# Attention in two layers: TensorE's batch loop of the second layer written out

## The diff under test

TensorE's program for the second layer is no loop on the engine any more. Python's loop writes the eight batches one after another, with b a plain number, so that every wait has a constant. The loops of the other engines, TensorE's loop in the first layer, and all matmuls, their operands and their order stay.

```diff
         pe.wait_ge(setup_done, 1)
-        with pe.Fori(0, B) as b:
+        for b in range(B):
             for half in range(HALVES):
                 queries_keys(b, half)
             pe.wait_ge(setup_done, 1 + KC)
```

## What the kernel has to compute

```python
# layer 1: b = 8, c = 512, n = 1024, query and key width 64
q = jnp.einsum('dc,bcn->bnd', Wq, xf) + bq
k = jnp.einsum('dc,bcn->bdn', Wk, xf) + bk[:, None]
scores = jnp.einsum('bnd,bdm->bnm', q, k)
atten = jax.nn.softmax(scores, axis=-1)
v = jnp.einsum('dc,bcn->bdn', Wv, xf) + bv[:, None]
res = jnp.einsum('bcj,bij->bci', v, atten)
out = res.reshape(b, c, h, w) * gamma + x
```

## Where the time went without the edit

| | us |
|---|---|
| time, median of 3 runs | 2584.06 (2583.71 to 2585.12) |
| profiled execution, its own time | 2586.49 |
| its span | 2584.7 |
| PE (TensorE matmuls) busy | 2533.7 (98%) |
| PE share of the chain that ended last | 91% |
| second layer, from its first matmul to the end | 1874.9 to 2584.7 |

### Profiler output for the unedited kernel

How to read it: one execution, slowest core, us unless ns; L and a number is a source line. 1 busy time by engine, 2 the same in 40 slices (tenths; PEclk the granted TensorE clock), 3 DMA queues, 4 the chain that set the end, 5 groups by cost and what they waited for, 6 DMA issues and landing times.

```text
span 2584.7 us, 40268 instructions
## 1 busy us (share of the span) xinstructions
PE 2533.7 (98%) x14080; PEld 1824.8 (71%) x14080; DVE 1756.0 (68%) x3115; ACT 975.6 (38%) x1222; POOL 1060.5 (41%) x445
## 2 busy tenths in 40 slices
PE   6999999999999999999999999999999999999998
PEld 4666765775676667658666766766687888888887
DVE  6698479658847975884697488568574466556555
ACT  2353155235414522541353155135442234224322
POOL 0496089229806931990595099149600000000000
PEclk9999999999999999999999999999999999999999
DMA  3663555275445526634563554365532312231222
GB/s 134 192 151 90 171 143 121 91 213 126 108 152 149 136 91 192 146 84 150 157 143 111 175 132 103 114 184 127 150 101 69 110 61 77 81 106 61 77 85 81
DMA packets 149249, 319.52 MB, mean 124 GB/s; under 512 B 22992, under 2 KB 23632, under 8 KB 149072
## 3 DMA queue, kind: packets, MB, share of 16 engines
q1 hardware_dynamic: 146512, 317.09, 43.1%
q10 hardware_dynamic: 2560, 0.26, 0.1%
HBM read 176.50 MB, written 100.66 MB: 107 GB/s over the span
## 4 chain that ended last, share of the span: by engine, by line
PE 91%; DMA 4%; DVE 2%; SPq 1%; issue 1%; ACT 0%; DVEq 0%; ACTq 0%
PE ps L764 17%; PE ps L710 16%; PE ps L678 14%; PE ps L1211 14%; PE ps L785 7%; PE ps L773 6%; PE ps L701 6%; PE ps L1162 4%; PE ps L1171 2%; PE ps L1183 2%; DMA l_k_ll<-l_k_ll 2%; PE ps L755 1%; PE ps L1153 1%; DMA q_hi_rows<-q_hi_scratch 1%; DMA k_lo_scratch<-pt 1%
## 5 line engine op out<-in xcount | busy, mean ns | idle before, releaser
L333 POOL TENSOR_TENSOR acc<-acc,pt 128x1024 f32<-128x1024 f32 x368 | 883.0, 2399 | 28.9
L532 DVE TENSOR_REDUCE half_max<-ps 128x1 f32<-128x512 f32 x1024 | 655.8, 686 | 145.4 <-PE ps L701 144.4
L366 ACT ACTIVATE pt<-ps 128x1024 f32<-128x1024 f32 x512 | 520.5, 1027 | 102.9 <-PE ps L710 87.1
L333 POOL TENSOR_TENSOR acc<-pt 128x1024 f32<-128x1024 f32 x64 | 153.8, 2403 | 748.7 <-ACT pt L366 748.6
L764 PE MATMUL ps<-pt,v_sb 128*64 128x512 f32 x2048 | 455.3, 597 | 0.0
L701 PE MATMUL ps<-k_hi_rows,q_hi_rows 64*128 64x512 f32 x1024 | 378.3, 429 | 8.0 <-DMA q_hi_rows<-q_hi_scratch 5.7
L764 PEld LDWEIGHTS ps<-pt,v_sb 128*64 128x64 f32 x2048 | 141.8, 137 | 274.9 <-issue 260.0
L678 PE MATMUL ps<-ho,wqkv_hi 128*128 128x512 f32 x1024 | 320.4, 394 | 0.0
L710 PE MATMUL ps<-q_hi_rows,k_hi_rows 64*128 64x512 f32 x1024 | 292.4, 400 | 0.0
L710 PE MATMUL ps<-q_hi_rows,k_lo_rows 64*128 64x512 f32 x1024 | 289.8, 391 | 0.0
L710 PE MATMUL ps<-q_lo_rows,k_hi_rows 64*128 64x512 f32 x1024 | 286.6, 390 | 0.0
(11 more groups left out here) (113 smaller groups left out, 3842.2 us busy)
## 6 DMA issues: line engine op xcount, KB each, us to landing
k_hi_rows<-k_hi_scratch SPq DMA_DIRECT2D x128, 256.0 KB, 4.3
k_lo_rows<-k_lo_scratch SPq DMA_DIRECT2D x128, 256.0 KB, 4.9
ho<-o_stage SPq DMA_DIRECT2D x128, 256.0 KB, 3.7
x_sb<-x_scratch SPq DMA_DIRECT2D x36, 512.0 KB, 5.0
x_res<-x_scratch SPq DMA_DIRECT2D x66, 256.0 KB, 3.0
xb<-x SPq DMA_DIRECT2D x32, 512.0 KB, 5.7
q_hi_scratch<-pt SPq DMA_DIRECT2D x64, 256.0 KB, 3.0
q_lo_scratch<-pt SPq DMA_DIRECT2D x64, 256.0 KB, 3.4
```

What stands on the lines that cost most here:

```text
L333: nc.gpsimd.tensor_tensor(sums, pt[:, 0, :] if j == 1 else sums, pt[:, j, :], ALU.add).then_inc(acc_done, 1)
L366: nc.scalar.activation(pt[:, t, :], ps[:, bank:bank + 2, :].rearrange("p a n -> p (a n)"), ACT.Exp).then_inc(exp_done, 1)
L532: nc.vector.tensor_reduce(half_max[:, c * QT // 2 + t, half:half + 1], ps[:, maxima_bank(h, j), :], AX_X, ALU.max, negate=True).then_inc(m ...
```

## Measured

New time over old: 1.0014, so close to no change.

| | before | after |
|---|---|---|
| time, median of 22 runs, us | 2584.05 (2577.80 to 2589.42) | 2588.59 (2584.43 to 2595.32) |
| ratio to before | | 1.0014 (1.0008 to 1.0021) |
| profiled execution, its own time, us | 2586.49 | 2586.57 |
| its span, us | 2584.7 | 2584.8 |
| second layer, first matmul to end, us | 1874.9 to 2584.7 (709.8) | 1870.9 to 2584.8 (713.9) |

The kernel became slower by 0.14%, 3.6 us by the ratio. The two profiled executions are equally long by chance, and the one after is among the shortest of its kernel: the second layer began 4 us earlier in it, with the same code before it, and then took 4.1 us more.

The account below looks back on a forecast made before the run. The prediction took TensorE's matmuls to bound the second layer, with the added instruction fetches hidden. From 2584.06 us it took off 1 us for simpler waits, giving 2583.0 us, range 2579.0 to 2586.0 us.

Parts of the forecast that it names:

- TensorE bounds the second layer and only the wait for the restacked keys breaks it: Second layer: matmuls fill nearly all of each batch; the one regular break is that transfer's wait, 1 to 2 us.
- 88.5 us for a batch: Second layer: the length of a batch, taken from the starts of the first and last batch's first product.
- The branch costs nothing that can be seen: Between batches of TensorE's second-layer loop: the next products follow at once at the full pace, 0.227 us each.
- 1 us of gain from simpler waits: TensorE's second-layer waits, compared with constants: at most 2.4 us over eight batches, only part register work, taken as 1 us.
- Some 30 more transfers, hidden: Fetching TensorE's eight written out second-layer bodies: some 30 more instruction transfers of about 16 KB, at no cost in time.
- The wait comes from ScalarE, VectorE and SyncE, whose programs do not change: Second layer, the wait for the restacked keys' transfer: 1 to 2 us per batch, due to engines with unchanged programs.
- The strongest other way: Second layer: fetches late or delaying the restacked keys' transfer, 1 us per batch, 2592 us; slower by over 0.2% got 0.07.

## Looking back

### Why the prediction was wrong

It said 2583.0 us, range 2579.0 to 2586.0, most likely within 0.2%. The time is 2588.59 us. That is within 0.2%, but above the range and on the slower side. The step that failed is that the added instruction transfers would all be hidden.

The main cause: with the batches written out, TensorE's code is fetched anew, and in one batch of eight, batch 5 counted from 0, a 16 KB instruction transfer meets the 256 KB store that ends the batch before. The store then lands 3.9 us after its issue and not 2.0. SyncE's queue behind it is 1.8 us late, and in it the six restacking transfers, which put parts of queries and keys on the other 64 partitions. TensorE waits 2.6 us for them before its scores and goes on at the lower clock. The batch took 92.0 us where it took 87.4 us in the kernel before; the other seven batches together were 0.5 us shorter. Of the 4.6 us, 1.8 us are the longer wait and 2.8 us matmuls at the lower clock. When the code was padded so that four batches met it, the kernel took 2595.12 us, 10.2 us more than the kernel before; those batches were 3.0 us longer than their neighbours. With TensorE's loop, and the loads where they were, five profiled kernels took 706.7 to 709.8 us for the second layer, the changed kernel took 713.9 us and the padded one 719.9 us. When the restacking got slack (the loads of the next batch's x issued behind it), the collision was still there and the batch took 86.22 us written out and 86.21 us with the loop. The loss of 3.6 us thus has the size of one collision: 4.6 us in the changed kernel, 2.6 us each by dividing the 10.2 us of the padded one, and 1.6 us in a kernel whose first layer was cut to two batches, where the clock did not fall. That the collision is the whole of the loss in the median is argued from these sizes, from one profiled execution of each kernel, and not shown.

Point by point:

- *TensorE bounds the second layer and only the wait for the restacked keys breaks it.* Right. With slack for the restacking that wait was gone, and the kernel with the loop took 2571.30 us, against 2584.50 us without. The prediction's 88.5 us for a batch was a misreading: the last batch's first matmul starts at 2489.86 us and not at 2494.4 us, which makes 87.9 us. The forecast did not use it.
- *The branch costs nothing that can be seen.* Right: the matmuls across the boundary keep 0.227 us with and without it. The Trainium skill, "Runtime: NRT & Kernel Launch", section "Instruction fetch mechanics", says that a taken branch to code outside the current window stalls the engine. For this loop the trace shows no stall: three instruction transfers in 710 us, no gap at the boundary.
- *1 us of gain from simpler waits.* Over-sized at most: batch 5 before and batch 6 after, both at full clock, were busy for 86.52 and 86.47 us, 0.05 us apart, 0.4 us over eight batches. With slack for the restacking a batch took 86.2 us in either form, and nothing of this was left.
- *Some 30 more transfers, hidden.* This step failed. There were 23 more, and TensorE never stood idle for its own code: with slack for the restacking a written out batch had no idle time. The prediction looked only for idle time of the engine that reads the code. The transfers share the DMA engines with data, and one was not hidden from a store that a queue waits for. The same section of the Trainium skill says that crossing a 16 KiB boundary is "mostly hidden"; the trace agrees for the engine and not for the store, which landed 1.9 us later.
- *The wait comes from ScalarE, VectorE and SyncE, whose programs do not change.* The programs stayed, but the sum took the wait to stay too, and that was wrong: in batch 5 SyncE's queue ran 1.8 us late.
- *The strongest other way: fetches hold up the restacked keys' transfer, 1 us in each of eight batches, 2592 us.* This was the right direction and nearly the mechanism, but the range, which ended at 2586.0 us, left no room for it. Its terms were off: one batch and not eight, 4.6 us and not 1, since the delay came through the store and SyncE's queue and the clock fell. Transfers among the restacking itself cost nothing where I tried them: with two 8 KB instruction transfers of GpSimd there in a batch the kernel took 2585.29 us, against 2584.99 us before.

What stays open: with the slack, the written out kernel was still 2.6 us slower in the medians of five runs (2573.86 and 2571.30 us, overlapping ratios), although its collision cost nothing, and its profile puts that ahead of the second layer. If that difference were real, it would be most of the 3.6 us; but over nine profiled kernels the second layer began at 1873.5 us on average where it was written out and at 1874.1 us where it was not. With a first layer of two batches the written out form was 2.0 us faster (1201.43 and 1203.43 us) although one of its batches met a transfer. Both differences are smaller than the spread of single runs (2572.08 to 2577.17 us for the first).

### What to carry to other kernels

The loop's body stayed on the chip here: after the first batch of the second layer no instruction transfer of TensorE came any more (3 in all). Written out, its code became DMA traffic (26 transfers), at places that moved with the instruction count. Ask of each such place which landing a queue waits for, above all the last landing before a chain that has no slack, and not only whether the engine runs out of code. The cure is slack in that chain: moving two loads behind the restacking gained 13 us, more than either form of the loop, and made the form irrelevant within the second layer.

### What was not expected of the hardware

- A single instruction packet of 16 KB took 1.6 us, and a 256 KB store beside it landed 1.9 us later than in the next batch: 8 of its 128 packets of 2 KB, the share of one of 16 DMA engines, came one at a time after the instruction packet had ended.
- GpSimd's instruction transfers were 8 KB each and took about 0.4 us (three took 0.5% of 16 engines' 14.7 us); TensorE's were 16 KB.
- Where such a transfer falls can be set by the length of the code: 50 redundant waits in a batch of 846 instructions cost TensorE no busy time (86.47 us either way), but they put a transfer on the store in four batches, and the kernel took 10.2 us more than the kernel before. The same waits at other places, without the collisions, were not run; the batches between them, which had the waits too, were 3.0 us shorter.
- A wait of 2.6 us was followed by 0.43 us from matmul to matmul and a mean granted clock of 0.96 over the batch, while waits of 3.1 and 2.2 us in two batches of the padded kernel were followed by none of it (clock 1.00). The Trainium skill, "TensorE: Matmul & The Clock Gate", section "What's actually happening", describes a gate that falls back to 1.2 GHz after idle time; the trace agrees in the level, and shows that the length of the wait alone does not decide it.
